# Graph attention on eight cores: the adjacency of two pairs in one transfer of 2 MB, from the ninth pair on

### Which function is being tuned?

```python
h = node_features @ W.T + b_W
a1, a2 = (a_vec[:D_OUT], a_vec[D_OUT:])
e = (h @ a1)[:, None] + (h @ a2)[None, :] + b_a[0]
e = jnp.where(e > 0, e, 0.2 * e)
scores = jnp.where(adjacency_matrix > 0, e, jnp.float32(NEG_INF))
attention = jax.nn.softmax(scores, axis=1)
h_prime = attention @ h
...
x = _layernorm(x + _L0_gnn_ref(x, adj, ...), axis=-1)
```

### Which lines change?

From pair 8 on, one transfer brings two pairs (16 KB for a partition) into two neighbouring slots. It is issued once the edges of both pairs that held the slots are made, and both pairs wait for the one landing. The array in HBM holds two pairs side by side for each partition, so the first 8 pairs, still one transfer each, read 8 KB out of rows of 16 KB. The rarely taken path at the end, not run on these inputs, reads through the same helper.

```diff
         def edges_room(eng, p):
-            eng.wait_ge(adj_in[p % ADJ_RING], (p // ADJ_RING + (p % ADJ_RING > 0)) * 16)
+            f = p if p < ADJ_RING else p - p % 2
+            eng.wait_ge(adj_in[f % ADJ_RING], (f // ADJ_RING + (f % ADJ_RING > 0)) * 16)
...
+            def adj_pair(p):
+                return adj_t[p // 2, :, p % 2 * PAIR * R:(p % 2 + 1) * PAIR * R]
...
-                else:
-                    if p >= ADJ_RING:
-
-                        sp.wait_ge(edge_done, p - ADJ_RING + 1)
-                        if act_edges_before(p - ADJ_RING + 1):
-                            sp.wait_ge(act_edge_done, act_edges_before(p - ADJ_RING + 1))
-                    sp.dma_start(adj_ring[:, p % ADJ_RING, :], adj_t[p]).then_inc(adj_in[p % ADJ_RING], 16)
+                elif p < ADJ_RING:
+                    sp.dma_start(adj_ring[:, p, :], adj_pair(p)).then_inc(adj_in[p], 16)
+                elif p % 2 == 0:
+
+                    sp.wait_ge(edge_done, p - ADJ_RING + 2)
+                    if act_edges_before(p - ADJ_RING + 2):
+                        sp.wait_ge(act_edge_done, act_edges_before(p - ADJ_RING + 2))
+                    sp.dma_start(adj_ring[:, p % ADJ_RING:p % ADJ_RING + 2, :].rearrange("p a n -> p (a n)"),
+                                 adj_t[p // 2]).then_inc(adj_in[p % ADJ_RING], 16)
...
-            "adj_t": _np.ascontiguousarray(adj[own].reshape(rows, pairs, PAIR, P).transpose(1, 3, 2, 0)).reshape(pairs, P, PAIR * rows),
+            "adj_t": _np.ascontiguousarray(adj[own].reshape(rows, pairs // 2, 2 * PAIR, P).transpose(1, 3, 2, 0)).reshape(pairs // 2, P, 2 * PAIR * rows),
```

More of the change, by code:

```diff
@@ L274, in _ @@
                             sp.wait_ge(far_read, n)
-                        sp.dma_start(adj_ring[:, 0, :], adj_t[n % PAIRS]).then_inc(far_adj, 16)
+                        sp.dma_start(adj_ring[:, 0, :], adj_pair(n % PAIRS)).then_inc(far_adj, 16)
                 for b in range(BLOCKS):
```

### What does the profiler show before the change?

The page is one execution under the profiler, slowest core; times in us unless marked ns, Lnnn a source line. Parts: engine busy times, 40 slices in busy tenths (PEclk is TensorE's granted clock), DMA queues, the critical chain, the costliest instruction groups (busy, mean ns, idle before and its releaser), DMA issues.

```text
span 157.2 us, 4167 instructions; the slowest of 8 cores (154.7 to 157.2 us)
## 1 busy us (share of the span) xinstructions
PE 138.5 (88%) x1614; PEld 123.5 (79%) x1614; DVE 142.4 (91%) x389; ACT 119.1 (76%) x159; POOL 1.1 (1%) x10
## 2 busy tenths in 40 slices
PE   5889495888879999999999999999999999999710
PEld 1568284777769988999999999999999999899500
DVE  4389958999999999999999999999999999689960
ACT  3119365079999999999989989999999999334410
POOL 2000000000000000000000000000000000000000
PEclk9999959999999999999999999999999999999995
DMA  6789999999999999999999999999999400001120
GB/s 63 217 213 392 303 323 308 326 343 346 321 328 346 328 340 306 316 340 327 328 317 331 340 344 327 342 348 329 334 344 336 165 19 0 4 2 33 33 67 13
DMA packets 7655, 39.85 MB, mean 254 GB/s; under 512 B 848, under 2 KB 2128, under 8 KB 3664
## 3 DMA queue, kind: packets, MB, share of 16 engines
q1 hardware_dynamic: 7632, 39.56, 76.8%
HBM read 39.03 MB, written 0.52 MB: 252 GB/s over the span
## 4 chain that ended last, share of the span: by engine, by line
PE 51%; DVE 22%; DMA 12%; issue 7%; SPq 3%; ACT 1%; DVEq 0%; ACTq 0%
PE psum L466 26%; PE psum L464 24%; DMA adj_ring<-adj_t 12%; DVE scrap L578 3%; DVE parts L621 3%; DVE prod L610 3%; DVE masks L641 2%; DVE masks L646 2%; DVE edge L636 1%; DVE y L772 1%; DVE o L795 1%; SPq L238 1%; DVE stats L777 1%; SPq L246 1%; ACT parts L327 1%
## 5 line engine op out<-in xcount | busy, mean ns | idle before, releaser
L464 PE MATMUL psum<-parts,masks 128*128 128x258 f16 x512 | 119.6, 275 | 7.5 <-DVE masks L646 5.2
L466 PE MATMUL psum<-parts,masks 128*128 128x129 f16 x1024 | 119.6, 223 | 0.0
L466 PEld LDWEIGHTS psum<-parts,masks 128*128 128x128 fp8e4 x1024 | 100.6, 98 | 7.2
L319 ACT ACTIVATE sign<-s_row,s_neg 128x1024 int8<-128x1024 f32 x62 | 67.3, 1136 | 0.0
L464 PEld LDWEIGHTS psum<-parts,masks 128*128 128x128 fp8e4 x512 | 50.8, 99 | 9.5 <-DVE masks L646 6.6
L636 DVE TENSOR_SCALAR edge<-adj_ring 128x2048 uint8<-128x2048 int32 (+1 forms) x31 | 30.3, 978 | 2.3 <-DMA adj_ring<-adj_t 2.3
L646 DVE SCALAR_TENSOR_TENSOR masks<-edge,masks 128x512 uint32<-128x512 uint32 x32 | 21.9, 684 | 0.1
L641 DVE SCALAR_TENSOR_TENSOR masks<-edge,sign 128x512 uint32<-128x512 uint32 x32 | 21.9, 684 | 0.0
L621 DVE TENSOR_TENSOR parts<-prod,parts 128x1032 f16<-128x1032 f32 x16 | 19.6, 1226 | 0.1
L610 DVE TENSOR_TENSOR prod<-x_all,vk 128x1032 f32<-128x1032 f32 x16 | 19.5, 1226 | 0.0
L327 ACT CAST parts<-prod 128x1032 f16<-128x1032 f32 x16 | 16.9, 1054 | 3.1 <-DVE prod L610 3.0
(11 more groups left out here) (83 smaller groups left out, 64.8 us busy)
## 6 DMA issues: line engine op xcount, KB each, us to landing
adj_ring<-adj_t SPq DMA_DIRECT2D x31, 1024.0 KB, 25.3
x_all<-x_groups SPq DMA_DIRECT2D x8, 516.0 KB, 23.5
adj_ring<-adj_t SPq DMA_DIRECT2D x2, 512.0 KB, 10.6
xt_own<-x_t SPq DMA_DIRECT2D x1, 512.0 KB, 7.7
x_rows<-x_own SPq DMA_DIRECT2D x1, 512.0 KB, 26.4
out<-o SPq DMA_DIRECT2D x8, 64.0 KB, 1.5
par<-params SPq DMA_DIRECT2D x1, 128.0 KB, 26.0
par<-params SPq DMA_DIRECT2D x1, 66.0 KB, 2.6
```

The source lines that it names most:

```text
L319: nc.scalar.activation(sign[:, p % SIGN_RING, k * R:(k + 1) * R], s1_row[:], ACT.Sign, bias=s2_neg[:, t:t + 1], scale=-1.0).then_inc(sign_ ...
L464: nc.tensor.matmul(acc_pos(b), mask(0), part(0, 0, PARTS), start=(t == 0), stop=(t == TILES - 1), skip_group_check=True)
L466: last = nc.tensor.matmul(acc_neg(b), mask(1), part(1, lo, lo + DA), start=False, stop=(t == TILES - 1 and lo > 0), skip_group_check=True)
```

### What were the times without the change?

| what | value |
|---|---|
| time, median of 3 | 158.68 us (158.59 to 159.34) |
| the profiled execution: time, span of its slowest core | 158.94 us, 157.2 us |
| TensorE busy | 138.5 us (88%) |
| VectorE busy | 142.4 us (91%) |
| ScalarE busy | 119.1 us (76%) |
| transfers of a pair (31): 1024 KB each, issue to landing | 25.3 us |
| transfers of features (8): 516 KB each, issue to landing | 23.5 us |
| HBM read | 39.03 MB |

### What did the forecast say?

Bounds in turn: the queue at the start, VectorE until 59.87 us, then TensorE. No wait appears and nothing on the path shortens: 158.68 + 0 + 0.1 for a core with less room, about 158.8 us, range 157.6 to 160.8.

### What happened to the run time?

The kernel now needs 2.5% more time.

The changed kernel took 162.89 us (162.48 to 163.7), the kernel before beside it 158.8 us: a ratio of 1.0251, 95% interval 1.0225 to 1.0277. It is slower by about 4 us, and the forecast of 158.8 us, no change, missed it. Measured once more on a later occasion, the ratio was 1.0157 (1.0119 to 1.0195).

What follows compares the result with a forecast made beforehand.

Steps and rivals of the forecast that it cites:

- the later issue leaves no gap: Even pairs from pair 8: transfers start one pair later, about 4 us, but over 4 MB still stand in the queue.
- where the change acts: Pairs 8 to 31: transfers held back by the ring, not the issuing engine; 24 issues become 12, off the path.
- slack taken twice: Even pair's transfer starts one pair later, about 4 us, and lands only with its partner, 1.05 MB or 3 us.
- landing = bytes ahead divided by the rate: Queue busy throughout, so 13.7 MB up to pair 9 puts pairs 8 and 9 near 47 to 48 us.
- 4 to 5 us of slack for the next ones: Pairs after 10 and 11, which land near 55 us against 58: slack of 4 to 5 us, no wait appears.
- Longer rows ... buys nothing: Longer rows might raise the queue's rate, but only after the start has passed, where it buys nothing.
- The way named to the other side: Slowest core's 2 to 3 us slack gone, fewer bytes moved or late landing: about 161 us; slower by over 0.5%: 0.29.

### Why was the prediction wrong?

**Main cause of the outcome.** From pair 8 on, VectorE can't start on the even pair of each two until its partner's bytes have landed too, and the kernel before had hardly any slack for that. On core 2 before, pair 18 landed at 86.5 us for an edge at 87.15 us, and its partner only at 89.7 us; with its partner it landed at 90.0 us. TensorE, which needs the masks made from these edges, lost 1.2 to 2.4 us on each of the eight cores between 84 and 100 us. The wait for the partner alone, put into the kernel before with its 1 MB transfers, made it 0.9% slower (159.51 against 158.11 us). On a later occasion the joined transfers of 2 MB, cut into rows of 8 KB, took 159.36 us against 158.01 us before, and rows of 16 KB cost another 1.0 us (160.41 against 159.36 us). These two parts, 1.4 and 1.0 us, are what the changed kernel lost there, 1.6%. On the first occasion it lost 2.5%, and the difference is open.

**Right: the later issue leaves no gap, and where the change acts.** The forecast said that SyncE waits for slots, that the issues are off the path, and that in a full queue a transfer issued later lands no later. Holding only the issue until two slots are free, with all else as before, changed nothing (ratio 1.0008, 0.9984 to 1.0032). Halving the number of issues bought nothing either: 1.0064 with transfers of 2 MB in 8 KB rows, 1.0076 with pairs of 1 MB and the same waits. The forecast also spoke of slack taken twice, by the later issue and by the partner. Its sum used only the second, and by the run above the first is zero.

**The step that failed: landing = bytes ahead divided by the rate, and the slack that followed from it.** The forecast put pairs 8 and 9 at 47 to 48 us with 2 to 3 us left, pairs 10 and 11 at 55 us against an edge at 58 us, and concluded "4 to 5 us of slack for the next ones" and no wait. On cores 0 and 2 none of this slack was there. Already in the kernel before, pair 9 landed at 49.9 us on core 2 and 50.5 us on core 0, when edge 8 had just started (49.75 and 50.15 us), and pair 11 at 57.75 and 58.85 us, when edge 10 had just started (57.59 and 58.0 us). In the changed kernel core 2 got pairs 8 and 9 at 50.4 us and waited 0.80 us, and pair 10 landed at 58.4 us. The sum was some 3 us early each time, and that was all the slack.

Two terms were mis-sized. First, a transfer is complete when its last bytes are in, and by then bytes of later transfers have moved. The first 22 slices on core 2 after, up to 88.6 us, moved 6784 x 4.03 = 27.3 MB, and 27.8 MB had gone by 90.0 us; all that was issued up to pair 19 is 26.4 MB, with 0.3 MB of instructions 26.7 MB. The landing was 1.1 MB, or 3.3 us, later than the bytes ahead say. The Trainium skill, DMA: Bandwidth & Descriptors, section Queues, rings and completion order, says that one copy is split over up to 16 rings and that completion is not first in, first out for an issuing engine. This trace agrees in so far as 1.1 MB of later bytes had moved at that landing; which part of the transfer ended last is not shown.

Second, the sum was worked out at pairs 8 to 11 and not carried on to pair 18. The rows and late parameters, 0.65 MB or 2.0 us at 333 GB/s, are issued behind pair 16. With them the forecast's own sum reaches 26.4 MB for pairs 18 and 19, near 86 us on core 0 before, against an edge at 87.55 us: 1.6 us of slack, not 4 to 5, and the 3 us above take more than that. With these loads moved behind pair 24, TensorE was busy throughout 84 to 100 us on all cores and the changed kernel took 159.54 us (ratio 1.0087).

**"Longer rows ... buys nothing" was too kind.** Rows of 16 KB cost 1.0 us against rows of 8 KB, at a queue rate of 332 and 333 GB/s in the two traces from 48 to 84 us. So the landing of a transfer, not the flow of bytes, is worse. Why is open; that a coarser piece makes the last part end later fits, but was not measured. The cost was seen with the 0.65 MB in place; with them moved, the kernel with 16 KB rows was level with the joint wait alone at 1 MB (1.0087 and 1.0086).

**The way named to the other side was the one that happened.** The forecast gave "about 161 us" if the slack of the slowest core was gone because the queue moves fewer bytes or a landing is late. The rate had not fallen (330 GB/s against 327 before, from 48 to 84 us); the landings were late, on all eight cores, and most at pair 18.

**Open: 0.9% of the first occasion.** There the queue moved 327 to 330 GB/s from 48 to 84 us, against 332 to 335 on the later ones. In addition the slowest core's clock fell after TensorE's stall. On core 2 the granted clock was 0.83 from 88 to 96 us and 0.95 in the next 8 us:

```profile
88.00:96.00 8.00, 6.11 (x64) 5.37 (x63) 6.16 (x12) 5.65 (x6) 0.00 (x0) 0.83 1.02 346
96.00:104.00 8.00, 8.00 (x103) 7.45 (x102) 8.00 (x20) 7.59 (x10) 0.00 (x0) 0.95 0.98 335
```

That is 8 x 0.17 + 8 x 0.05 = 1.8 us of clock, an estimate. Ahead of it TensorE had stood idle for 1.89 us:

```profile
91.92 0.28 PE L470 MATMUL psum<-parts,masks 128*128 128x258 f16 x1 [1.89 <-DVE masks L652]
```

Core 0 had the longer waits, 3.3 against 2.8 us of TensorE's time lost between 48 and 100 us, and no fall there, and ended at 159.4 us against 161.1. In the chain of core 2 the level of 1.2 GHz is seen directly, in pieces twice as long:

```profile
93.23 0.11 PE psum L470
93.34 0.12 PE psum L472 x2
93.47 0.21 PE psum L470
93.68 0.22 PE psum L472 x2
```

The Trainium skill, TensorE: Matmul & The Clock Gate, section What's actually happening, says that "the default state is throttled, and activity releases the throttle"; by that rule a stall can cost more than its own length, and core 2 agrees, while the seven other cores stalled without a fall in this stretch. The clock is not the whole of it: in the slowest execution of the first occasion (163.7 us) two cores took 161.9 us, one at a mean granted clock of 0.947 and one at 0.975. No run separates the rate of the queue, the clock and the rest of that occasion.

### What carries over to other kernels?

In a full queue, ask when the last byte of the work needed next lands, not how many issues there are: joining two transfers makes the earlier one as late as the later one, at 1 MB and 333 GB/s 3.1 us, and it is paid wherever there is less slack than that. Look for the place with the least slack over the whole run, by the landing of each transfer against the start of its reader. Read the landings from the trace where it has them: here the kernel before already showed partners landing at or after the edges that would wait for them, while the sum of bytes was 3 us too early. Count everything that is issued ahead; a small load that nobody needs yet, put in the wrong place, takes that slack; here moving 0.65 MB took out the largest wait, and the ratio was 1.0087 instead of 1.0157 to 1.0251 on the other occasions. If transfers must be joined, keeping the rows at 8 KB was the cheaper form here.

### What did the runs show of the hardware?

- A transfer held back by 3.4 us at its issue landed no later, with a full queue ahead of it (pair 18 took 24.6 us to landing and landed at 86.2 us, against 27.7 us and 86.5 us before, on another occasion; ratio 1.0008).
- A landing came when 1.1 MB of later transfers' bytes had already moved, 3.3 us later than bytes ahead divided by the rate (pairs 18 and 19 after, core 2).
- 128 rows of 16 KB landed later than 256 rows of 8 KB in the same 2 MB transfer (26.9 against 25.7 us to landing for pairs 18 and 19 on core 2) at nearly the same rate of the queue.
- Rows of 8 KB read out of an array at a pitch of 16 KB cost nothing that could be measured (1.0076 against 1.0078 for contiguous ones, on different occasions).
